# One block of a linear-attention transformer with experts: VectorE, ScalarE, GpSimd and SyncE take the same work in another order

### Which function is being tuned?

```
x = x + attention(layernorm(x))          # x: 32 x 256 x 128
x = x + experts(layernorm(x))

attention: 16 heads, q and k of 16 columns, v of 64
  A = tril( f(q) . f(k) ), f(x) = [1, x/d^(1/4), vec(x x^T)/sqrt(2d)]
  y = (A v) * z,  z = 1 / (row sums + eps);  out = y Wo
experts: scores = x[:, 0, :] Wr + br;  top 2 of 8
  mean over the two of  gelu(x W1[e] + b1[e]) W2[e] + b2[e]
```

### What was edited?

Same instructions, same TensorE list, same number of transfers. The order in four lists differs:

- SyncE: the load of x (L384) goes from behind z's broadcast to ahead of the store of k; the output (L395) goes ahead of the second load of x (L392).
- GpSimd: the first norm's inverse deviation goes from behind mask 2 to ahead of mask 1; the picks for the second product (L447) go behind mask 1 and the sum of biases.
- ScalarE: squares 2 and 3 go ahead of the copy of y 3 and of GELU, square 5 ahead of the copy of y 0, x2T ahead of the copy of y 1; the halving of b2 in iteration 2 goes from the front of the iteration to behind k's high half.
- VectorE: the first norm's moments go from behind `add_one(2)` to behind `add_one(0)`; the four `normalise` and k's low half come ahead of `add_one(1)`; z comes ahead of `add_one(2)`; the choice of experts and xT's low half come ahead of the output. In iteration -1 `maxima(1)` and the moments come ahead of q's low half, and the scaling of v is spread between other steps.

```diff
@@ SyncE
+                if HEAD in it.parts and (not isinstance(b, int) or b + 3 < B):
+                    reach_apart(sp, xn_done, b + 2, w_loaded["q"])
+                    sp.dma_start(x_in[nxt][:, :, :], x_v[batch(b) + 3]).then_inc(x_loaded[nxt], 16)
                 if HEAD in it.parts:
                     store_parts(b, 1, "k")
...
-                if HEAD in it.parts and (not isinstance(b, int) or b + 3 < B):
-
-                    reach_apart(sp, xn_done, b + 2, w_loaded["q"])
-                    sp.dma_start(x_in[nxt][:, :, :], x_v[batch(b) + 3]).then_inc(x_loaded[nxt], 16)
-                if isinstance(b, int) and b == 0:
-                    load_rest()
+                if EXP in it.parts:
+                    reach_apart(sp, y_out_done, b - 2, w_loaded["q"])
+                    sp.dma_start(out_v[batch(b) - 3], y_out[:, :, :]).then_inc(stored, 16)
...
+                if isinstance(b, int) and b == 0:
+                    load_rest()
@@ GpSimd
                     mask(0)
                 if EXP in it.parts:
+                    pool.tensor_tensor(b2_sum[:, :], b2_half[:, bass.ds(at[0], 1), :], b2_half[:, bass.ds(at[1], 1), :],
+                                       ALU.add).then_inc(b2_summed, 1)
+                if NORM in it.parts:
+                    inverse_deviation(b + 3, mv1, mv1_done, var1, var1_done, rstd1, rstd1_done)
+                if it.attends:
+                    mask(1)
+                if EXP in it.parts:
                     for k in range(TOP):
                         last = pool.tensor_copy(w2_sel[:, k, :], w2_sb[:, bass.ds(at[k], 1), :])
                     last.then_inc(down_picked, 1)
@@ ScalarE
+                if it.attends:
+                    square(2)
+                    square(3)
+                if SUM in it.parts:
+                    copy_y(3, 0, nxt)
                 if EXP in it.parts:
...
-                if it.attends:
-                    square(2)
-                if SUM in it.parts:
-                    copy_y(3, 0, nxt)
-                if it.attends:
-                    square(3)
-
+                if it.attends:
                     square(4)
+                    square(5)
                     copy_y(0, 1, par)
-                    square(5)
...
                     square(6)
                     square(7)
-                    copy_y(1, 1, par)
                 if OUT in it.parts:
...
                     nc.scalar.activation(x2T[:, :], ps("x2T")[:, 0:L], ACT.Copy).then_inc(x2T_copied, 1)
+                if it.attends:
+                    copy_y(1, 1, par)
@@ VectorE, the new order of a whole iteration
                 if it.attends:
                     add_one(0)
                 if b == -1:
                     maxima(1)
                 if NORM in it.parts:
...
                     moments(x_in[par], bn1, bn1_done, mv1, mv1_done, b + 3)
                 if HEAD in it.parts:
                     low_part("q", 0)
                 if b == -1:
                     scale_weights(1)
                 if OUT in it.parts:
                     normalise(0)
                     normalise(1)
                     normalise(2)
                     normalise(3)
                 if HEAD in it.parts:
                     low_part("k", 1)
                 if it.attends:
                     add_one(1)
...
                 if SUM in it.parts:
                     reach(dve, sums_loaded, times(32, b, 0))
...
                 if it.attends:
                     add_one(2)
                     add_one(3)
                     add_keys(0)
                 if b == -1:
                     finish_scales(1)
                 if OUT in it.parts:
...
                     moments(x1, bn2, bn2_done, mv2, mv2_done, b - 1)
                 if it.attends:
                     add_one(4)
                 if NORM in it.parts:
...
                     norm(x_in[par], mv1, rstd1, rstd1_done, xn, xn_done, b + 3)
                 if b == -1:
                     split_weights("v")
...
                 if it.attends:
                     add_keys(1)
...
                     add_one(5)
                 if OUT in it.parts:
...
                     norm(x1, mv2, rstd2, rstd2_done, xn2, xn2_done, b - 1)
                 if it.attends:
                     add_one(6)
                     add_one(7)
                     add_keys(2)
                 if OUT in it.parts:
...
                     dve.max_index(best_at[:, :], best[:, :], scores[:, :]).then_inc(chosen, 1)
                 if NORM in it.parts:
...
                     dve.tensor_tensor(xT_lo[:, :], ps("xT")[:, 0:L], xT_hi[:, :], ALU.subtract).then_inc(xT_split, 1)
                 if EXP in it.parts:
...
                     dve.scalar_tensor_tensor(y_out[:, :, :], ps("down")[:, 0:T * D].rearrange("p (t d) -> p t d", t=T),
                                              1.0 / TOP, x1_b2[:, :, :], ALU.mult, ALU.add).then_inc(y_out_done, 1)
                 if it.attends:
                     add_keys(3)
```

More of the change, by code:

```diff
@@ L448, in run @@
                     last.then_inc(down_picked, 1)
-                    pool.tensor_tensor(b2_sum[:, :], b2_half[:, bass.ds(at[0], 1), :], b2_half[:, bass.ds(at[1], 1), :],
-                                       ALU.add).then_inc(b2_summed, 1)
-                if it.attends:
-                    mask(1)
-                if EXP in it.parts:
                     reach_apart(pool, b2_summed, b - 2, consts_done)
@@ L513, in run @@
                     act.wait_ge(scales_done[0], 1)
-                if isinstance(b, int) and b == 2:
-                    act.wait_ge(rest_loaded, 16 * 7)
-                    b2_flat = b2_half[:, :, :].rearrange("p e d -> p (e d)")
-                    nc.scalar.activation(b2_flat, b2_flat, ACT.Copy, scale=1.0 / TOP).then_inc(b2_halved, 1)
                 if it.attends:
@@ L530, in run @@
                     high_part("k", 1)
+                if isinstance(b, int) and b == 2:
+                    act.wait_ge(rest_loaded, 16 * 7)
+                    b2_flat = b2_half[:, :, :].rearrange("p e d -> p (e d)")
+                    nc.scalar.activation(b2_flat, b2_flat, ACT.Copy, scale=1.0 / TOP).then_inc(b2_halved, 1)
+                if it.attends:
[3 more added lines that the diff above has]
+                    copy_y(3, 0, nxt)
                 if EXP in it.parts:
@@ L551, in run @@
                     copy_v(1)
-                if HEAD in it.parts:
                     copy_v(2)
@@ L714, in run @@
                     moments(x_in[par], bn1, bn1_done, mv1, mv1_done, b + 3)
+                if HEAD in it.parts:
+                    low_part("q", 0)
+                if b == -1:
+                    scale_weights(1)
+                if OUT in it.parts:
+                    normalise(0)
+                    normalise(1)
+                    normalise(2)
+                    normalise(3)
+                if HEAD in it.parts:
+                    low_part("k", 1)
+                if it.attends:
+                    add_one(1)
                 if b == -2:
                     maxima(0)
-                if it.attends:
-                    add_one(3)
-                    add_keys(0)
                 if SUM in it.parts:
@@ L727, in run @@
                     dve.reciprocal(z[:, :], denom[:, :]).then_inc(z_done, 1)
+                if it.attends:
+                    add_one(2)
+                    add_one(3)
+                    add_keys(0)
+                if b == -1:
+                    finish_scales(1)
                 if OUT in it.parts:
@@ L741, in run @@
                     norm(x_in[par], mv1, rstd1, rstd1_done, xn, xn_done, b + 3)
+                if b == -1:
+                    split_weights("v")
+                if b == -2:
+                    scale_weights(0)
+                if it.attends:
+                    add_keys(1)
+                if b == -2:
+                    finish_scales(0)
                 if it.attends:
@@ L746, in run @@
                     norm(x1, mv2, rstd2, rstd2_done, xn2, xn2_done, b - 1)
-                if b == -2:
-                    scale_weights(0)
-                    finish_scales(0)
-                    split_weights("q")
                 if it.attends:
-                    add_keys(1)
                     add_one(6)
+                    add_one(7)
                     add_keys(2)
-                    add_one(7)
-                if EXP in it.parts:
-                    reach(dve, unit_done["down"], b - 2)
-                    if OUT in it.parts:
-                        reach(dve, unit_done["router"], b - 1)
-                    reach(dve, x1_b2_done, b - 2)
-                    reach(dve, stored, times(16, b, -3))
-                    dve.scalar_tensor_tensor(y_out[:, :, :], ps("down")[:, 0:T * D].rearrange("p (t d) -> p t d", t=T),
-                                             1.0 / TOP, x1_b2[:, :, :], ALU.mult, ALU.add).then_inc(y_out_done, 1)
                 if OUT in it.parts:
@@ L778, in run @@
```

(13 more changed lines are left out.)

24 lines of the change are left out of this document (removed).

### Where does the old version spend its time?

The page is one execution under the profiler, slowest core; times in us unless marked ns, Lnnn a source line. Parts: engine busy times, 40 slices in busy tenths (PEclk is TensorE's granted clock), DMA queues, the critical chain, the costliest instruction groups (busy, mean ns, idle before and its releaser), DMA issues. The chain is left out here.

```text
span 697.0 us, 18121 instructions
## 1 busy us (share of the span) xinstructions
PE 654.8 (94%) x5958; PEld 436.0 (63%) x5958; DVE 523.4 (75%) x1279; ACT 460.4 (66%) x739; POOL 355.6 (51%) x651
## 2 busy tenths in 40 slices
PE   2889999999999999999999999999999999999854
PEld 1446666666666666766666666666666766665553
DVE  6576887778788877877887778788877878876621
ACT  1785777676667867766677676667776766677400
POOL 1343555555555555555555555555555555555521
PEclk9899999999999999999999999999999999999976
DMA  3476565666555656655565656555656655554330
GB/s 113 139 219 180 129 164 146 163 170 157 145 140 145 151 152 159 174 149 142 132 163 140 163 161 165 139 144 138 159 145 159 175 157 137 147 141 109 79 76 15
DMA packets 89388, 100.77 MB, mean 145 GB/s; under 512 B 16146, under 2 KB 76818, under 8 KB 85266
## 3 DMA queue, kind: packets, MB, share of 16 engines
q1 hardware_dynamic: 89362, 100.44, 55.4%
HBM read 78.39 MB, written 21.50 MB: 143 GB/s over the span
## 5 line engine op out<-in xcount | busy, mean ns | idle before, releaser
L429 POOL TENSOR_SCALAR_AFFINE_SELECT a_sb<-a_sb 128x512 f32<-128x512 f32 x256 | 186.9, 730 | 188.1 <-DVE a_sb L649 188.1
L487 ACT ACTIVATE a_sb<-ps_s,t_scale 128x768 f32<-128x768 f32 x256 | 223.9, 908 | 80.2 <-PE ps_s L822 79.1
L649 DVE TENSOR_SCALAR a_sb<-a_sb 128x768 f32<-128x768 f32 x256 | 163.4, 639 | 57.4 <-ACT a_sb L487 56.8
L839 PE MATMUL ps_y<-a_sb,v_sb 128*64 128x256 f32 (+1 forms) x2048 | 196.0, 334 | 0.0
L839 PEld LDWEIGHTS ps_y<-a_sb,v_sb 128*64 128x64 f32 x2048 | 127.7, 137 | 57.6 <-issue 21.0
L895 PE MATMUL ps_m<-wo_sb,y_sb 128*128 128x128 f32 x1024 | 123.6, 279 | 0.0
L895 PEld LDWEIGHTS ps_m<-wo_sb,y_sb 128*128 128x128 f32 x1024 | 117.9, 193 | 5.5 <-issue 5.3
L495 ACT ACTIVATE y_sb<-ps_y 128x512 f32<-128x512 f32 x128 | 77.9, 609 | 36.3 <-PE ps_y L839 36.3
L686 DVE TENSOR_TENSOR y_sb<-z_wide,y_sb 128x512 f32<-128x512 f32 x128 | 94.9, 781 | 0.0
L509 ACT ACTIVATE v_sb<-ps_m,v_scale 128x512 f32<-128x512 f32 x128 | 83.4, 711 | 8.3 <-PE ps_m L885 8.3
L655 DVE TENSOR_TENSOR a_sb<-a_sb 128x512 f32<-128x512 f32 x128 | 87.0, 679 | 0.5 <-POOL a_sb L429 0.5
(11 more groups left out here) (75 smaller groups left out, 781.1 us busy)
## 6 DMA issues: line engine op xcount, KB each, us to landing
z_wide<-inverse_sums SPq DMA_DIRECT2D x64, 512.0 KB, 6.6
qk_parts<-qk_parts_sb SPq DMA_DIRECT2D x64, 256.0 KB, 2.2
q_stack<-qk_parts SPq DMA_DIRECT2D x64, 256.0 KB, 3.0
k_stack<-qk_parts SPq DMA_DIRECT2D x64, 256.0 KB, 3.0
x_in<-in_L_attn_hidden_states SPq DMA_DIRECT2D x32, 128.0 KB, 7.2
x_res<-in_L_attn_hidden_states SPq DMA_DIRECT2D x32, 128.0 KB, 6.9
out<-y_out SPq DMA_DIRECT2D x32, 128.0 KB, 2.1
w_sb<-in_L_ffn_W SPq DMA_DIRECT2D x2, 512.0 KB
```

The lines of the kernel that those rows point to most:

```text
L429: pool.affine_select(out=blocks, in_=blocks, compare_op=ALU.is_ge, fill=0.0, base=0, pattern=[[0, 2], [0, 2], [1, P]], channel_multiplier= ...
L487: nc.scalar.activation(a_sb[par][:, p, :, P:P + HC], ps_s[p % 2][:, :, 0:HC], ACT.Square, bias=1.0, scale=t_scale[:, 0:1]).then_inc(square ...
L649: dve.tensor_scalar(part, part, 1.0, None, ALU.add).then_inc(one_added[p], 1)
L839: last = pe.matmul(ps_y[i * DV:(i + 1) * DV, p % 2, 0:cols[1] - cols[0]], v_sb[side][:, t, h * DV:(h + 1) * DV], a_sb[side][:, p, i, cols[ ...
```

### What were the times without the change?

| | |
|---|---|
| median of 3 runs | 697.63 us (695.86 to 698.86) |
| profiled execution | 699.17 us |
| its span, first to last instruction | 697.0 us |
| TensorE busy | 654.8 us, 94% |
| VectorE, ScalarE, GpSimd busy | 75%, 66%, 51% |
| mean granted TensorE clock | 0.977 |

### What was expected?

TensorE bounds the kernel, busy 654.8 of 697.0 us; only its idle time before 74 and after 639 us can move. Start 1.4 plus end 2.8 gives 4.2 us, so 693.4 against the median 697.63; range 691.0 to 696.7.

### Faster or slower?

Faster: a run takes 0.78% less time than it did.

The changed kernel takes 691.83 us, median of 4 runs (691.15 to 693.57), where the kernel before, run beside it, has 697.68 (695.86 to 698.86). The ratio is 0.9922, 95% interval 0.9893 to 0.9951: 5.85 us faster. The forecast was 4.2 us, and the range 691.0 to 696.7.

A forecast was written before the change was run, and what follows sets the result against it.

The forecast's parts named there:

- the rival with more: Start of iteration 2: a shorter wait keeps the clock from falling, 1.0 us more gained, 692.4 us; chance 0.08.
- the middle: Whole iterations 3 to 30, 74 to 639 us: TensorE is full, so nothing is won or lost, 0 us.
- v's scaling: Start, VectorE: maxima(1) begins in idle time, so v starts 0.3 us sooner, bounds 0 to 0.5.
- k's stack: Start of iteration 2: the chain of transfers TensorE waits for gains 0.4 us, bounds -0.3 to 1.0.
- x2T, iteration 2: Router in iteration 2: its wait for x2T's copy, behind a copy of y, goes; 0.7 us, bounds 0.4 to 0.7.
- up, iteration 31: End, iteration 31: experts chosen ahead of the output release the up projection 0.4 us sooner, bounds -0.1 to 0.45.
- scores 7, net: End, iteration 31: the 1.2 us wait for square 5 goes, a later copy costs about 0.3; net 1.0, bounds 0.6 to 1.2.
- row sums, iteration 32: End, iteration 32: the 0.9 us wait for add_keys(3) shrinks as squares 6 and 7 delay it less; 0.6, bounds 0 to 0.9.
- up, iteration 32: End, iteration 32: experts chosen sooner by another 0.3 us, bounds 0 to 0.5.
- up, iteration 33: End, iteration 33: choice 0.35 us sooner, but the pick overlaps normalise; 0.15 taken, bounds 0 to 0.35.
- up, iteration 34: End, iteration 34: no normalise beside the pick, so the earlier choice gains 0.35 us in full.
- the slower rival: Loop: z's earlier place makes VectorE wait for the sums; at 6.5 us landing 28 us lost, 725 us; chance 0.07.

The follow-up runs named there:

- ScalarE's order alone: The kernel before with only ScalarE's part of the change: 694.76 us, ratio 0.9959.
- sums late: The changed kernel with SyncE issuing the row sums' transfer behind the store of k and the reload of q: 741.98 us, ratio 1.0637.
- VectorE's alone: The kernel before with only VectorE's and GpSimd's part of the change: 695.53 us, ratio 0.9967.
- z put back: The changed kernel with VectorE's denominators and z again behind add_one(2), add_one(3) and add_keys(0): 691.51 us, ratio 0.9923.

### Why was the prediction right, and where it was not?

The forecast of a small gain from the two ends held, and 691.83 lies in the range, near its lower end. It is nearer to the rival with more (692.4, chance 0.08) than to the forecast (693.4). The sum was 1.65 us short: 1.3 of that is the middle, which it put at nothing.

| step | forecast, us | measured, us |
|---|---|---|
| v's scaling | 0.3 (0 to 0.5) | 0.56 there, 0 by iteration 1 |
| k's stack | 0.4 (-0.3 to 1.0) | about 1.0, not shown |
| x2T, iteration 2 | 0.7 (0.4 to 0.7) | 0.7 |
| the middle | 0 | 1.3 |
| up, iteration 31 | 0.4 | 0.51 |
| scores 7, net | 1.0 (0.6 to 1.2) | 0.97 |
| row sums, iteration 32 | 0.6 (0 to 0.9) | 0.07 |
| up, iteration 32 | 0.3 (0 to 0.5) | 0.15 |
| up, iteration 33 | 0.15 (0 to 0.35) | 0.27 |
| up, iteration 34 | 0.35 | 0.39 |

That the steps other than the middle add up to 4.06, near the 4.2, is in part luck: the row sums gave 0.53 less than forecast and v 0.3 less, the stack 0.6 more.

The up steps are the differences of the waits 1.04, 0.86, 4.21, 3.24 and 0.53, 0.71, 3.94, 2.85; scores 7 and the row sums are what TensorE gained on its place relative to the start of iteration 31 (weighted values 2, 3 at 15.25 and 13.77 us into it, row sums at 20.52 and 18.97).

- **v.** Right in kind, a little over its bound, and lost again. Every trace with VectorE's new order has v at 17.47 to 17.74 us, or 18.45 once; those with the old one at 18.30 to 18.80. Iteration 0 then gave the 0.56 back in the traced execution (scores at 23.38 against 23.41), because the clock rose later: after, v's matmuls took about 0.63 us up to the last, at 22.39; before, the last, at 22.88, took 0.38. Over the traces iteration 1 starts at 35.5 us on average with the new order of VectorE (eight traces) and with the old (four), so nothing of it reaches iteration 2. Ahead of the wait for k's stack a gain counts only if the chain of transfers moves with it, as the prediction itself says of iterations 0 and 1, and the store of q went out no sooner (40.07 us after, 39.86 before): the 0.3 had no place in the sum. Its working there, 10.76 + 3.27 + 2.0, gives 16.03 and not 16.05, which changes nothing; the split moved from 16.08 to 15.53.
- **k's stack.** The prediction called iteration 2 starting over 1.5 us sooner a sign of error, and it started 1.8 sooner; a wait for the stack as long or longer was a sign of being right, and it fell from 2.01 to 0.73. Four traces whose work ahead of that point is the change's have the start at 51.31, 51.60, 52.15 and 52.83, mean 51.97, and two that have there what before has at 53.13 and 52.73, mean 52.93. The means are 1.0 us apart, but the two groups overlap, and the start lay sooner with each engine's order alone as well (above). So about 1.0 us is likely the change's, which is not shown, and the rest of the 1.8 is the landing of a few transfers. As nothing of v is left there, all of it stands against the 0.4, at its upper bound. The step also missed that x is now wanted early (above).
- **The clock.** That it would not fall in iteration 2 was part of the rival with more. In the pair of traces that came true and is 18.34 + 0.71 against 20.63, or 1.6 us; the prediction had priced 2.0 us of low clock at 1.0, and it lasted 3.4. It is not all the change's: at this place the clock fell with single waits of 2.01 (before) and 2.46 us (ScalarE's order alone) for k's stack and of 6.0 for a mask (sums late), and with none of 1.63 or less in the other traces.
- **The middle: the step that failed.** "TensorE is busy 564.3 of 565.0 us", "so nothing can be won there". The busy time was full but for 0.7 us, of which 0.5 lay at the branches, and iterations differed in length by 0.11 us or more, which the earlier trace rows hide; the starts of iterations, which the prediction never listed, would have shown it. Every second one paid for a branch that came too late behind x2T's copy.
- **Scores 7** held: 0.97, with the copy of y late next at 0.28, as said (about 0.3).
- **Row sums: mis-sized.** The wait shrank by 0.42 (0.91 to 0.49), but TensorE reached it later by a new wait of 0.20 for the second norm and by some lost overlap, and gained only 0.07 in place of 0.6. ScalarE's order alone leaves this wait at 0.97, so it was not squares 6 and 7 that held `add_keys(3)`, as the step said; VectorE's alone shortens it to 0.44. Before, VectorE works without a pause from 649.94 to `add_keys(3)` at 654.69: it was its own list, and it comes to that step 1.57 us sooner after (19.71 and 18.14 us from the start of iteration 31), hardly more than the 1.48 that TensorE had gained by scores 7.
- **The up projections.** Sum 1.32 against 1.2. The thought that an earlier choice gains nothing where `normalise` hides the pick (iteration 33) was too strict: 0.27.
- **z's new place, the slower rival.** The sums landed with 2.5 us from issue to VectorE (215.20 to 217.69 in iteration 10), quiet as in the earlier trace rows, not the 5.5 that would hurt. The mechanism and its bill are as described: made to happen, it took 1.5 us in each of 28 iterations. Its room was put at 3.0 us (5.5 less 2.5) and is about 2.3.

Added up, 0.7 for x2T, 1.3 in the middle and 2.36 at the end come from waits and iteration lengths that repeat from trace to trace; with about 1.0 for iteration 2's start that is 5.4 of 5.85. The two traces themselves are 2.56 apart at the end, 0.2 more, since the low clock of the last iterations falls on other work in each. The remaining 0.5 can be the clock in those executions of before in which it fell in iteration 2; that is argued, not shown.

### What carries over to other kernels?

A busy share of 99.9% does not say that a loop has its shortest length: list the starts of the iterations, and if they alternate, look at how far the sequencer's branch leads the next matmul, and at the last wait ahead of it. When a step moves forward on one engine, move what feeds it (here the load of x) in the same change, or the gain becomes a wait elsewhere. Where the end of a kernel waits for small GpSimd copies, hold back the two-input VectorE work beside them: one wait of two lines, in the last iterations only, won 2.3 us of TensorE's waits.

### What did the runs show of the hardware that was not expected?

- The loop's branch on TensorE costs nothing when it starts 0.86 us or more ahead of the next matmul, and 0.11 us per trip (of two iterations) when it starts 0.49 ahead of where that matmul would have started. The last branch, which leaves the loop, costs nothing at 0.49. Its compare-and-branch of 208 ns is in the trace, the loss is in no wait.
- GpSimd's copy of one column is 0.19 us alone and 0.65 beside a VectorE operation with two inputs; a copy of 128x128 went from 0.30 to 2.80 beside four of them in a row. In turn four of these went from 2.58 to 3.44 us.
- The same store of q, issued at 39.9 to 40.1 us behind the loading of the weights, landed 7.2 us later in one execution (before), 3.8 later in another (after, at 43.91), and 5.5 later, at 45.44, with z put back, whose work up to there is the change's. The start of one execution is no measure of a step of half a microsecond there.
